# A decoder layer with attention and routed experts: the residual is added in the experts' blocks, and pads, gelus, loads and row stores are put in another order

## Chip, cores and metric

The kernel runs on one core of one Trainium2 chip, in one launch. The metric is the device time in microseconds (us). Three runs of the kernel before took 670.54, 672.20 and 676.65 us, so the median is 672.2 us.

## What is computed

The input `x` has 32 rows of 128 tokens of width 128; a second input, the context, has 32 rows of 120 tokens. All arithmetic shown is in float32. The layer is cut here to what matters:

```python
x = layernorm(x + attn(x, x, x, sa_weights, causal=True),  ln1_g, ln1_b)    # 16 heads of width 8
x = layernorm(x + attn(x, ctx, ctx, ca_weights, causal=False), ln2_g, ln2_b)
# mixture of experts: 4096 tokens, 8 experts, the two best of each token
probs = softmax(xf @ router_w + router_b)
topw, topi = top_k(probs, 2);  topw = softmax(topw)
combine = zeros((T, 8)).at[arange(T)[:, None], topi].add(topw)
h = gelu(einsum('td,edf->etf', xf, w1) + b1)        # 128 -> 512, for every expert
eo = einsum('etf,efd->etd', h, w2) + b2             # 512 -> 128
x = layernorm(x + einsum('etd,te->td', eo, combine), ln3_g, ln3_b)
```

With e the exponential of the gap between the two best probabilities (second minus best), the two weights of a token are 1/(1+e) and e/(1+e).

## The kernel before

**Attention.** A unit is one row of `x` in one of the two attentions, so there are 64 units; `ORDER` lists them, and a group is four rows. The loop over slots n runs from -11 to 66, and each engine has its own program for a slot, in four quarters u = 0 to 3. In slot n PE computes the plain scores of unit n+4 (L658, for the row maximum that DVE takes at L947) and the transposed scores of unit n (L665, for the exponential at L832). The products with the values (L687) of unit n-1 and the small products behind them follow. Float32 operands are cut into three bfloat16 parts; keys and queries of a group are projected (L602, L609), split over ACT, DVE and POOL (L801 to L815, L1006, L1011, L1140, L1144), stored to DRAM and loaded back in another layout into `k_pack` and `q_pack` (L516, L520), a ring of five buffers. Two stretches of 32 partitions of each `k_pack` buffer are set to ones first, by DVE at L936. The projections of the first group run in slots -11 to -9, and the first plain scores in slot -4. Constants come from POOL (L1087 to L1117, with the two zeroed value tiles at L1099), and all weights of both attentions are loaded in slot -11 at L554 by SP, whose program is in order.

**Norms.** After the fourth row of a group POOL computes the deviation with a power (L1150 to L1155), ACT normalises (L855) and POOL multiplies and adds the gain rows (L1172, L1177). The last group is finished behind the loop by `Closing` (L1219).

**Routing.** Four `Router` objects choose the two experts of each token: the first for tiles 0 to 11 (slots 44 to 55), the second for tiles 12 to 19 (slots 57 to 63), the third and fourth for the last 8 and 4 tiles, behind the attention. Each has logits on PE, an exponential on ACT, `choose_best`, `choose_second`, `places` and `weigh` on DVE (L230 to L287), a second exponential on ACT for the gap (L202), and row stores on POOL (L304), two indirect DMAs a tile, into regions of `rows_dram` that belong to the experts. A stored row holds 128 values, an id and a share of weight. The second router's stores are issued in slots 60 to 63, two tiles a slot. POOL waits for the last of them at the end of the attention (L1214), before all engines pass a barrier.

**Experts.** 39 blocks of 256 rows are worked through. The first 12 ("early") need only rows of the first 20 tiles; the other 27 ("late") need the table that DVE makes from all counts (L1601 to L1616), the pads that SP stores behind each expert's rows (L1392), and the fourth router's stores. For a block PE transposes the rows (`turn`, L1443), multiplies with w1 (`up`, L1453) and with w2 (`down`, L1463); ACT applies the gelu (L1522). DVE adds b2 (L1589) and multiplies by the share (L1598); POOL scatters the result rows (L1691 early, L1698 late) with ids that DVE copied (`where`, L1581). In the body of block j PE runs turn(j+2), up(j+1), down(j). Late rows come into two buffers `x_rows` (L1389); the load of block j waits until the share of block j-2 has been copied (L1388).

**End.** SP waits for all scatters, and loads both results of every token (L1423). For each of 8 groups PE adds three terms with products by the identity (x2 at L1503, the two results at L1505 and L1506), DVE takes moments (L1649 to L1656), POOL the power (L1716), ACT normalises (L1559), DVE multiplies by the gain (L1667), POOL adds (L1722) and SP stores (L1426).

## Time and profile before

| what | value |
| --- | --- |
| median of 3 runs | 672.2 us |
| profiled execution, own time | 676.79 us |
| its span | 675.0 us |
| mean granted clock of TensorE | 0.872 |
| PE busy | 550.7 us (82%) |
| DVE / ACT / POOL busy | 377.1 / 369.2 / 373.4 us |
| chain that ended last | POOL 10%, issue 9%, DMA 5%, PE 4% |
| busiest PE lines | L665 107.8, L658 107.2, L1463 79.0, L1453 75.9 us |

The span runs from the first to the last instruction of the profiled execution; the own time beside it is that execution's whole time, and it lies above the median of the three runs. PE is busy for most of the span, but a busy PE at a granted clock of 0.50 gets half as much done as one at 1.00. So the busy shares have to be read stage by stage beside the clock. Every engine works through its program in order; a wait stands with the instruction that it held up.

### The profile page before, as it was taken

What the parts mean: (1) busy time and instruction counts of PE and PEld (TensorE: products, weight loads), DVE (VectorE), ACT (ScalarE), POOL (GpSimd) and SP (SyncE); (2) the same over time, 40 slices, a digit from 0 to 9 for tenths busy, and PEclk for the clock granted to TensorE, in tenths of its full rate; (3) what the DMA queues carried; (4) which work ended last, traced back from release to release, by engine and by line L of the source; (5) the groups of instructions that cost most, each with busy time, mean ns of one, the idle gap of its engine ahead of it and who ended that gap; (6) DMA issues with size and microseconds to landing.
All of it is one profiled execution on the core that took longest, in us unless ns stands there. A gap on an engine that the chain in (4) does not pass through costs nothing. (4 is left out here: it accounts for less than half of the span.)

```text
span 675.0 us, 17748 instructions
## 1 busy us (share of the span) xinstructions
PE 550.7 (82%) x6028; PEld 401.5 (59%) x6067; DVE 377.1 (56%) x1106; ACT 369.2 (55%) x823; POOL 373.4 (55%) x521
## 2 busy tenths in 40 slices
PE   3698998788888987888888778747888999999490
PEld 1245554555655555556565456536788999999230
DVE  7745666566766675765775547525552434343182
ACT  2216676676776686676666557424844444444052
POOL 4206766765448356464338752663377377755274
PEclk9557999899998998999667876767889999999795
DMA  4964564766777688758544420106445555553542
GB/s 124 268 151 107 160 140 120 162 162 156 137 183 169 124 183 233 150 124 165 94 117 122 134 72 3 38 29 163 106 131 163 140 162 155 158 149 102 177 143 73
DMA packets 128165, 91.95 MB, mean 136 GB/s; under 512 B 26360, under 2 KB 117752, under 8 KB 128088
## 3 DMA queue, kind: packets, MB, share of 16 engines
q1 hardware_dynamic: 123544, 81.56, 50.7%
q0 software_dynamic: 4544, 9.38, 4.1%
q8 instruction: 46, 0.75, 0.5%
q14 instruction: 31, 0.25, 0.1%
HBM read 52.14 MB, written 38.24 MB: 134 GB/s over the span
## 5 line engine op out<-in xcount | busy, mean ns | idle before, releaser
L947 DVE TENSOR_REDUCE row_max<-bank 128x4 f32<-128x512 f32 (+1 forms) x256 | 166.8, 669 | 137.5 <-PE bank L658 132.1
L832 ACT ACTIVATE probs<-bank 128x512 f32<-128x512 f32 (+1 forms) x256 | 148.8, 594 | 64.4 <-PE bank L665 60.2
L658 PE MATMUL bank<-k_pack,q_pack 48*128 48x128 bf16 (+1 forms) x1024 | 107.2, 234 | 25.8 <-issue 8.1
L1125 POOL TENSOR_SCALAR_AFFINE_SELECT probs<-probs 128x512 f32<-128x512 f32 x128 | 80.3, 635 | 71.1 <-ACT probs L832 70.6
L658 PEld LDWEIGHTS bank<-k_pack,q_pack 48*128 48x128 bf16 x1024 | 63.8, 101 | 87.0 <-issue 72.5
L665 PE MATMUL bank<-q_pack,k_pack 50*128 50x128 bf16 (+1 forms) x1024 | 107.8, 237 | 0.4 <-ACT probs L832 0.4
L1522 ACT ACTIVATE hidden<-bank,b_all 128x256 f32<-128x256 f32 x156 | 64.8, 472 | 64.0 <-PE bank L1453 63.1
L1463 PE MATMUL bank<-w_all,hidden 128*128 x624 | 79.0, 282 | 7.9 <-ACT hidden L1522 7.1
L1463 PEld LDWEIGHTS bank<-w_all,hidden 128*128 128x128 f32 x624 | 78.1, 198 | 10.6 <-issue 8.8
L1453 PE MATMUL bank<-x_t,w 128*128 128x256 f32 x312 | 75.9, 387 | 0.0
L1698 POOL DMA_INDIRECT result_dram<-result,where x54 | 51.7, 958 | 35.1 <-DVE result L1598 23.8
L665 PEld LDWEIGHTS bank<-q_pack,k_pack 50*128 50x128 bf16 (+1 forms) x1024 | 69.7, 122 | 2.3 <-issue 0.8
L1453 PEld LDWEIGHTS bank<-x_t,w 128*128 128x128 f32 x312 | 57.8, 196 | 6.6
L1589 DVE TENSOR_TENSOR plain<-bank,b_all 128x256 f32<-128x256 f32 x39 | 16.6, 425 | 69.1 <-PE bank L1463 66.2
L687 PE MATMUL bank<-probs,v_ext_cross 120*32 120x128 f32 x1024 | 41.8, 314 | 7.5 <-DVE summed_cross L987 5.0
L649 PE MATMUL bank<-mask,ident_b 128*128 128x512 bf16 x90 | 38.8, 431 | 4.8 <-DMA q_pack<-q_dram 4.7
L687 PE MATMUL bank<-probs,v_ext_self 128*32 128x128 f32 x1024 | 36.2, 284 | 3.9 <-DVE summed_self L987 1.5
L687 PEld LDWEIGHTS bank<-probs,v_ext_cross 120*32 120x32 f32 x1024 | 31.4, 125 | 13.3 <-issue 5.6
L1140 POOL TENSOR_TENSOR k_parts<-k_res,k_parts 128x512 bf16<-128x512 f32 (+1 forms) x16 | 18.0, 1127 | 38.0 <-ACT k_parts L806 38.0
L844 ACT ACTIVATE values<-bank 128x256 f32<-128x256 f32 x64 | 24.5, 383 | 26.2 <-PE bank L687 26.2
L694 PE MATMUL bank<-ident,values 128*128 128x128 f32 x128 | 31.2, 329 | 9.1 <-ACT values L844 8.9
L1133 POOL CAST max_parts<-row_max 128x32 bf16<-128x32 f32 x32 | 6.8, 211 | 47.9 <-DVE row_max L947 47.9
(333 smaller groups left out, 991.0 us busy)
## 6 DMA issues: line engine op xcount, KB each, us to landing
q_pack<-q_dram SPq DMA_DIRECT2D x64, 192.0 KB, 4.8
w<-in_L_xattn_e_w SPq DMA_DIRECT2D x39, 256.0 KB
q_dram<-q_parts SPq DMA_DIRECT2D x16, 384.0 KB, 3.2
k_pack<-k_dram SPq DMA_DIRECT2D x32, 192.0 KB, 4.2
k_pack<-k_dram SPq DMA_DIRECT2D x32, 180.0 KB, 3.9
q_dram<-q_parts SPq DMA_DIRECT2D x16, 256.0 KB, 3.7
f_y<-result_dram SPq DMA_DIRECT2D x16, 256.0 KB, 6.1
x_rows<-rows_dram SPq DMA_DIRECT2D x27, 130.0 KB
```

The source lines that it names most:

```text
L649: nc.tensor.matmul(bank[:], ident_b[:], mask[:].rearrange("p h k -> p (h k)"), start=True, stop=False)
L658: mm = nc.tensor.matmul(bank[:, i * keys_n:(i + 1) * keys_n], q_pack[r0:r0 + ROWS, r_n, a, j_n * SQ:(j_n + 1) * SQ], k_pack[r0:r0 + ROWS, ...
L665: mm = nc.tensor.matmul(t_bank[u % 2][0:keys, i * SQ:(i + 1) * SQ], k_pack[r0:r0 + ROWS + SHIFT, r, a, j * keys:(j + 1) * keys], q_pack[r0 ...
L687: mm = nc.tensor.matmul(o_bank[k % 2][32 * j:32 * j + 32, SQ * side:SQ * (side + 1)], flat[:, at:at + 32], probs[0:keys, k % 2, PROB_SLOT[ ...
L694: mm = nc.tensor.transpose(o_bank[k % 2][:, 256 + 128 * side:384 + 128 * side], values[:, k % 2, side], ident[:])
L832: nc.scalar.activation(probs[0:keys, n % 2, 4 * u:4 * u + 4].rearrange("p h q -> p (h q)"), t_bank[u % 2][0:keys, :], ACT.Exp, scale=SCORE ...
L947: v.tensor_reduce(row_max[:, h % 2, j, NAT_SIDE[u], 4 * (u // 2):4 * (u // 2) + 4], n_bank[u % 2][:, 0:4 * keys].rearrange("p (h k) -> p h ...
L1125: gp.affine_select(out=p, in_=p, compare_op=ALU.is_ge, fill=0.0, base=0, pattern=[[0, 4], [1, SQ]], channel_multiplier=-1).then_inc(select ...
L1453: nc.tensor.matmul(hb[2 * i + c // 2][:, c % 2 * BLK:(c % 2 + 1) * BLK], w1[r][:, c * 128:(c + 1) * 128], xt[i][:], start=True, stop=True) ...
L1463: mm = nc.tensor.matmul(yb[i][:, a * D:(a + 1) * D], hid[i][:, c, a * 128:(a + 1) * 128], w2[:, bass.ds(e, 1), c, :].rearrange("p a d -> p ...
L1522: nc.scalar.activation(hid[i][:, c, :], hb[2 * i + c // 2][:, c % 2 * BLK:(c % 2 + 1) * BLK], ACT.Gelu, bias=b1[:, bass.ds(e, 1), c]).then ...
L1698: gp.indirect_dma_start(result_dram, bass.IndirectOffsetOnAxis(ap=where[r][:, a:a + 1], axis=0), res[r][:, a, :], None).then_inc(placed[r] ...
```

## The change

The edits fall into five parts.

1. **Start.** DVE's ones move to POOL, over all 128 partitions of a `k_pack` buffer (two buffers ahead of the slots, three in slot -7); POOL's zeroed value tiles move to slots -4 and -3. ACT runs one exponential of a column before anything else. Fourteen of SP's loads leave slot -11 for slots -2 to 2, and the loads of the third x group and the first context group go to the place where later groups have theirs. PE runs 14 products of 512 columns in slot -4 ahead of the first scores, whose result nobody reads.
2. **Slots 60 to 64.** The second router's `places` is cut in two (`tile_starts` in quarter (60, 0), the rest and `weigh` in (60, 2)), its stores are put at eight listed quarters up to slot 64, DVE does the gain rows of the group that closes at unit 59, and the wait for the stores moves from POOL to the head of SP's program for the experts (and to POOL ahead of its own stores there).
3. **First twelve blocks.** The third router is finished on DVE ahead of block 0; the fourth's steps come a block earlier. POOL computes e to the power of the gap. ACT runs a gelu of one column ahead of block 0 and again in block 1, behind the fourth router's exponential. The zeroing of the pads moves to block 2, the large pad store to block 8.
4. **Blocks.** The shares of a token sum to 2 (the factor 0.5 in `weigh`), and each block adds its own rows to its result: the sum of a token's two results is twice the wanted sum, and the last norm has 4 times its epsilon. Late rows come into four buffers, and the load of block j waits for the result of block j-4. In late blocks turn(j+2) follows up(j+1). The copy of the shares is gone.
5. **End.** Two products a group instead of three; variance, power and offset are taken for the groups (0), (1, 2), (3, 4), (5, 6), (7).

```diff
+    def power_gap(self, e):
+        pool = self.nc.gpsimd
+        self.await_(pool, "gap_done", 1)
+        pool.tensor_tensor(self.w1["egap"][:], e, self.w1["gap"][:], ALU.pow).then_inc(self.sems["gap_exped"], 1)
...
-    def places(self, counts):
+    def tile_starts(self, counts):
...
+        self.starts = ahead[now]
+
+    def places(self):
+
+        v, w8, link = self.nc.vector, self.w8, self.link
+        link(v.tensor_tensor(w8["pos"][:], w8["within"][:], self.starts[:], ALU.add))
...
-        self.link(v.tensor_scalar(w1["den"][:], w1["egap"][:], 1.0, None, ALU.add))
+        self.link(v.tensor_scalar(w1["den"][:], w1["egap"][:], 1.0, 0.5, ALU.add, ALU.mult))
...
+    LAST_SCORED = UNITS - LEAD - 4
+    SECOND_STORES = ((60, 3), (61, 1), (61, 3), (62, 1), (63, 1), (63, 3), (64, 1), (64, 3))
...
-            into.append((tile[k][:], t[f"L0_xattn_{p}_{w}"]))
+            (rest_loads if (k, w) == (CROSS, "wv") else into).append((tile[k][:], t[f"L0_xattn_{p}_{w}"]))
...
+    REST_AT, REST_SLOTS, WARM = -2, 5, 14
...
-                    sp.dma_start(dst, src).then_inc(late_in, 16)
-                load_x(2)
-                load_context(0)
+                    sp.dma_start(dst, src).then_inc(early_in, 16)
             for i, kind, g in groups_at(TURN_AT, n + 3):
-                if kind == SELF and g > 2:
+                if kind == SELF and g >= 2:
                     load_x(g)
-                if kind == CROSS and g > 0:
+                if kind == CROSS:
...
+            if REST_AT <= n < REST_AT + REST_SLOTS:
+                for dst, src in rest_loads[n - REST_AT::REST_SLOTS]:
+                    sp.dma_start(dst, src).then_inc(rest_in, 16)
...
+                for i in range(WARM):
+                    nc.tensor.matmul(n_bank[i % 2][:], ident_b[:], mask[:].rearrange("p h k -> p (h k)"), start=True, stop=True)
...
+        act.wait_ge(ident_done, 2)
+        nc.scalar.activation(exp_seen[:], ident[:, 0:1], ACT.Exp)
         act.wait_ge(first_in, FIRST_LOADS)
         for n in SLOTS_:
-            if n == 0:
-                act.wait_ge(late_in, LATE_LOADS)
+            if n == 7:
+                act.wait_ge(rest_in, REST_LOADS)
...
-        def ones(r):
-            for r0 in (32, 96):
-                v.memset(k_pack[r0:r0 + 32, r].rearrange("p a t -> p (a t)"), 1.0).then_inc(k_ones, 1)
...
+        def last_gain(l, g):
+            x = x2_all[:, GB * g:GB * (g + 1), :]
+            over = lambda tile: tile[:].unsqueeze(1).to_broadcast([128, GB, D])
+            dve.wait_ge(z_done, l + 1)
+            v.tensor_tensor(x, x, over(ln_g_rows[CROSS]), ALU.mult).then_inc(gain_done, 1)
+            dve.wait_ge(gain_done, l + 1)
+            v.tensor_tensor(x, x, over(ln_b_rows[CROSS]), ALU.add).then_inc(x2_done, 1)
...
-                r2.places(counts_early)
+                r2.tile_starts(counts_early)
+            if (n, u) == (60, 2):
+                r2.places()
...
+        def values_frame(kind):
+
+            gp.memset(v_ext[kind][:].rearrange("p b h w -> p (b h w)"), 0.0).then_inc(pool_step, 1)
+            pool.wait_ge(pool_step, 2 + kind)
             gp.memset(v_ext[kind][:].rearrange("p b h w -> p (b h) w")[:, :, 24:25], 1.0).then_inc(v_zeroed, 1)
...
+        def ones(r):
+            gp.memset(k_pack[:, r].rearrange("p a t -> p (a t)"), 1.0).then_inc(k_ones, 1)
...
-            if 60 <= n < 64 and u in (1, 3):
-                second_router.scatter([2 * (n - 60) + u // 2])
-
+            if (n, u) in SECOND_STORES:
+                second_router.scatter([SECOND_STORES.index((n, u))])
+
+        ones(0)
+        ones(1)
         for n in SLOTS_:
+            if n == -7:
+                for r in range(2, RING):
+                    ones(r)
+            if n in (-4, -3):
+                values_frame(n + 4)
...
-        second_router.await_(pool, "scattered", 16 * TOPK * GB * (SECOND_TILES // GB))
...
-    xr = two("x_rows", [128, NT2, ROW])
+    xr = [sb(f"x_rows{r}", [128, NT2, ROW]) for r in range(4)]
...
+    BATCHES = ((0,), (1, 2), (3, 4), (5, 6), (7,))
...
-                wait(sp, share_done, j - EARLY - 1)
-                sp.dma_start(xr[i][:], rows_dram[bass.ds(at, BLK)].rearrange("(a p) r -> p a r", p=128)).then_inc(x_in[i], 16)
+                if not (isinstance(n, int) and j < EARLY + 4):
+                    sp.wait_ge(res_done, j - 3)
+                sp.dma_start(xr[r][:], rows_dram[bass.ds(at, BLK)].rearrange("(a p) r -> p a r", p=128)).then_inc(x_in[r], 16)
...
-                if is_block(n, r, 4):
+                if is_block(n, r, 8):
...
+            early_router.await_(sp, "scattered", 16 * TOPK * SECOND_TILES)
...
-                    if not is_last(*follower(n, r)):
+                    if is_early(n, r):
                         turn(*follower(*follower(n, r)))
-                    if is_block(n, r, 1):
-                        third.counts()
-                    if is_block(n, r, 3):
-                        wait(pe, plain_done, 2)
-                        fourth.counts()
                     up(*follower(n, r))
+                    if not (is_early(n, r) or is_last(*follower(n, r))):
+                        turn(*follower(*follower(n, r)))
                 if is_block(n, r, 0):
-                    fourth.logits(0)
+                    third.counts()
                     fourth.await_(pe, "shift_done", 1)
                 if is_block(n, r, 1):
                     third.await_(pe, "counts_read", 1)
+                if is_block(n, r, 2):
+                    wait(pe, plain_done, 2)
+                    fourth.counts()
...
-            up(0, 0)
             pe.wait_ge(closing.done, 1)
             fourth.turn(0)
+            up(0, 0)
+            third.await_(pe, "shift_done", 1)
+            fourth.logits(0)
...
-                nc.tensor.matmul(hb[g % BUFS][:], ident[:], flat(x2_all[:, GB * g:GB * (g + 1), :]), start=True, stop=False)
                 pe.wait_ge(f_in[g], 16 * TOPK)
-                nc.tensor.matmul(hb[g % BUFS][:], ident[:], flat(y[g][:, 0]), start=False, stop=False)
+                nc.tensor.matmul(hb[g % BUFS][:], ident[:], flat(y[g][:, 0]), start=True, stop=False)
...
-                    third.exp_gap()
+                    fourth.exp_logits()
+                    nc.scalar.activation(gelu_seen[:], closing.minus_half[:, 0:1], ACT.Gelu)
                     fourth.copy_rows(0, 0)
                     fourth.copy_rows(0, 1)
-                if j == 3:
-                    fourth.exp_gap()
...
+            third.exp_logits()
             copy_first(0)
             copy_first(1)
-            third.exp_logits()
+            fourth.copy_turned(0)
+            nc.scalar.activation(gelu_seen[:], closing.minus_half[:, 0:1], ACT.Gelu)
             for g in range(THIRD_GROUPS):
                 third.copy_rows(g, 0)
-            fourth.copy_turned(0)
-            fourth.exp_logits()
...
-                    op = v.tensor_scalar(into[:, a], plain[i][:, a], part[:, a:a + 1], None, ALU.mult)
+                    op = v.scalar_tensor_tensor(into[:, a], plain[i][:, a], rows[:, a, SHARE:SHARE + 1], rows[:, a, 0:D], ALU.mult, ALU.add)
...
-                    third.places(counts_third)
-                    third.weigh()
-                if is_block(n, r, 1):
                     fourth.choose_best()
                     fourth.choose_second()
+                if is_block(n, r, 1):
+                    fourth.tile_starts(count_all)
+                    fourth.places()
+                    fourth.weigh()
                 if is_block(n, r, 2):
-                    fourth.places(count_all)
-                    fourth.weigh()
+                    v.memset(pad[:, :, :, 0:D], 0.0).then_inc(consts, 1)
+                    v.memset(pad[:, :, :, SHARE:ROW], 0.0).then_inc(consts, 1)
...
-            v.memset(pad[:, :, :, 0:D], 0.0).then_inc(consts, 1)
-            v.memset(pad[:, :, :, SHARE:ROW], 0.0).then_inc(consts, 1)
             third.choose_best()
             fourth.shift_logits()
             third.choose_second()
+            third.tile_starts(counts_third)
+            third.places()
+            third.weigh()
...
+            for b in range(len(BATCHES)):
+                more = BATCHES[b + 1] if b + 1 < len(BATCHES) else ()
+                for g in more[:1]:
                     moments(g)
-                if 1 <= g <= G:
-                    offset(g - 1)
-                if g >= 2:
-                    gain(g - 2)
+                offset(b)
+                for g in more[1:]:
+                    moments(g)
+                if more:
+                    variance(b + 1)
+                for g in BATCHES[b]:
+                    gain(g)
...
-            third.scatter(range(THIRD_TILES))
+            early_router.await_(pool, "scattered", 16 * TOPK * SECOND_TILES)
+            third.scatter(range(GB))
+            fourth.power_gap(closing.euler[:, 0:GB])
+            third.scatter(range(GB, THIRD_TILES))
...
+            def deviation(b):
+                pool.wait_ge(ve_done, b + 1)
+                gp.tensor_tensor(span(rs, b), span(ve, b), span(mh, b), ALU.pow).then_inc(rs_done, 1)
```

## Rows read from the trace of the kernel before

**Rows 1.** Stages: us; PE, PEld, DVE, ACT, POOL busy; clock, DMA, GB/s.

```profile
26.80:58.30 31.50, 29.71 (x147) 14.03 (x150) 16.70 (x29) 8.36 (x15) 8.00 (x12) 0.50 0.67 170
519.50:626.30 106.80, 106.80 (x744) 100.53 (x744) 41.04 (x166) 46.74 (x112) 67.07 (x70) 1.00 0.52 144
```

**Rows 2.** Timeline of the start: start, length, engine, line, operation, wait.

```profile
4.55 1.79 POOL L1099 MEMSET v_ext_cross<- 128x2048 f32 x1
...
5.08 1.28 ACT L795 ACT_TABLE_LOAD   x1 [4.95 <-PE bank L590]
...
9.19 0.69 ACT L801 ACTIVATE k_parts<-bank,bk_self 128x512 bf16<-128x512 f32 x1 [2.23 <-PE bank L602]
...
12.49 1.76 DVE L936 MEMSET k_pack<- 32x2048 bf16 x1 [0.48 <-issue]
...
12.82 0.43 SPq L554 DMA_DIRECT2D ln_b_col<-in_L_xattn_ln_b  x1
...
14.29 0.75 DVE L1006 SCALAR_TENSOR_TENSOR k_res<-bank,bk_self,k_parts 128x512 f32<-128x512 f32 x1
...
17.80 1.15 POOL L1144 TENSOR_TENSOR q_parts<-q_res,q_parts 128x512 bf16<-128x512 f32 x1 [0.86 <-ACT q_parts L815]
...
26.82 0.59 PE L649 MATMUL bank<-mask,ident_b 128*128 128x512 bf16 x1 [4.71 <-DMA q_pack<-q_dram]
```

**Rows 3.** Timeline of the first score products, the same columns.

```profile
29.50 0.61 PE L658 MATMUL bank<-k_pack,q_pack 48*128 48x128 bf16 x4
...
30.14 0.69 DVE L947 TENSOR_REDUCE row_max<-bank 128x4 f32<-128x512 f32 x1 [0.21 <-PE bank L658]
```

**Rows 4.** Timeline of units 60 to 63.

```profile
426.11 1.94 PE L687 MATMUL bank<-probs,v_ext_cross 120*32 120x128 f32 x32 [4.58 <-DVE summed_cross L987]
...
441.64 0.24 POOL L1150 TENSOR_SCALAR var_eps<-mean_var 128x4 f32<-128x4 f32 x1
...
443.63 0.88 ACT L855 ACTIVATE x_all<-summed_cross,offset,rstd 128x128 f32<-128x128 f32 x2 [4.00 <-POOL offset L1155]
```

**Rows 5.** Timeline of the experts' first twelve blocks.

```profile
473.60 3.78 PE L1463 MATMUL bank<-w_all,hidden 128*128 x16 [5.27 <-ACT hidden L1522]
...
482.70 1.09 POOL L304 DMA_INDIRECT rows_dram<-third_rows,third_slot  x1 [20.55 <-DVE third_rows L287]
...
485.36 0.96 POOL L304 DMA_INDIRECT rows_dram<-third_rows,third_slot  x1 [0.30 <-issue]
...
495.69 0.16 DVE L1606 CAST pad_row<-pad_at 1x8 int32<-1x8 f32 x1
...
511.56 1.72 SPq L1394 DMA_DIRECT2D rows_dram<-pad  x2
...
517.15 0.40 SPq L1389 DMA_DIRECT2D x_rows<-rows_dram  x1
...
519.50 0.44 PE L1443 MATMUL bank<-ident,x_rows 128*128 128x128 f32 x2 [2.15 <-DMA x_rows<-rows_dram]
```

**Rows 6.** Timeline of a late block; then DMA issues: KB each, us to landing.

```profile
564.34 0.38 PE L1443 MATMUL bank<-ident,x_rows 128*128 128x128 f32 x2
...
565.42 0.48 DVE L1598 TENSOR_SCALAR result<-plain,share 128x128 f32<-128x128 f32 x2 [0.34 <-DVE plain L1589]
...
566.28 1.95 PE L1463 MATMUL bank<-w_all,hidden 128*128 x16
...
first_x<-rows_dram SPq DMA_DIRECT2D x12, 130.0 KB, 2.8
...
f_y<-result_dram SPq DMA_DIRECT2D x16, 256.0 KB, 6.1
```

**Rows 7.** Costliest groups of 639 to 667: busy us, mean ns, idle before.

```profile
L1716 POOL TENSOR_TENSOR f_rs<-f_ve,minus_half 128x4 f32<-128x4 f32 x8 | 10.8, 1351 | 14.2 <-DVE f_ve L1656 13.7
...
L1722 POOL TENSOR_TENSOR f_out<-f_zg,f_b 128x512 f32<-128x512 f32 x8 | 10.1, 1260 | 1.3 <-DVE f_zg L1667 1.3
...
L1503 PE MATMUL bank<-x_all,ident 128*128 128x512 f32 x14 | 7.1, 592 | 0.0
```

152 lines of the change are left out of this document (78 added, 74 removed).

## Prediction

> **What bounds the kernel now.** I read the busy time by stage first, because a busy PE means little without its clock. Two stages of it stand here [rows 1]. From 26.8 to 58.3 us PE is busy 29.71 of 31.50 us at a granted clock of 0.50, which is its lower level, 1.2 GHz. From 519.5 to 626.3 us, with most of the late expert blocks, it is busy 106.80 of 106.80 us at 1.00: there the array itself is the limit. A block has 26 PE instructions, so 744 of them are 28.6 blocks, 3.73 us each. The change takes no product out of these blocks, so it must win elsewhere: in the start, in slots 60 to 64, in the first twelve blocks, and in the end. The timelines of these four show waits, and I go through them in order.
>
> **Start.** The first key part is ready at 9.19 + 0.69 = 9.88 us, but DVE takes the rest only at 14.29, behind memsets of `k_pack`, and SP is busy with loads until 12.82 + 0.43 = 13.25 [rows 2]. Both block the same step, so one wait of 14.29 - 9.88 = 4.4 us goes. The table load of 1.28 us ahead of ACT's first copy goes as well [rows 2], which makes 5.7. I take 5.4, since first weights could hold back a little; the bounds are 4.0 and 6. POOL's last query part then ends near 13.5 instead of 17.80 + 1.15 = 18.95, and the trip through DRAM until the first mask product at 26.82, 7.9 us, stays. POOL pays for the ones: five memsets of 2048 columns at some 1.79 us [rows 2]. Two take the time of the value tiles that are moved away; three (5.4 us) stand in slot -7 ahead of the second group's parts, which POOL had to do only from 27 us on in the old order. The value tiles (3.6 us) are hidden in slots -4 and -3. SP issues 14 loads of 0.43 us, 6.0 us, in slots -2 to 2 ahead of later packs; spread over five slots of 3 us or more I cost them at nothing, and at up to 6 us if a pack was just in time.
>
> **The clock.** The 14 products run where PE waited 4.71 us for `q_pack` [rows 2]. At the lower level one takes up to 0.59 us [rows 2], so 14 take at most 8.3, of which 4.7 lie in the wait: between 0 and 3.6 us of delay, and I take 0.8. If they bring the higher level of 2.4 GHz and it stays, a quarter of a slot, now 1.08 us (mask and four products, 0.61 us for the four [rows 3], overlapping), falls to the 0.69 us of DVE's maximum [rows 3], say 0.72. Sixteen quarters give 16 x 0.36 = 5.8 us. The other 14 us up to 58.3 are larger products and chains through ACT, DVE and DMA; half of PE's time there would be 7, and I take 2 of them. That is 7 us net. The bounds are half of all the PE time there, 14.9 us, and a loss of 3.6. Late next is DVE, and behind it the packs of later groups.
>
> The Trainium skill, page "TensorE: Matmul & The Clock Gate", section "Part 1: The HAM clock gate", says that the array is throttled by default and that sustained matmul work lifts the throttle. By that rule the 94% busy stretch would have been lifted without help, and the products would be worth nothing; the trace speaks against this reading, with 0.50 throughout. What this leaves open is whether such work keeps the level that it did not reach.
>
> **Slots 60 to 64.** PE waits 4.58 us for DVE's residual, which stands behind the whole of `places` and `weigh` [rows 4]. With these cut in two I take half of it, 2.3. Then POOL: a store costs 0.96 + 0.30 = 1.26 us [rows 5], twelve of them stand ahead of the deviation at 441.64, and ACT waits 4.00 us for it at 443.63, with the last unit's exponentials behind it [rows 4]. Now eight stand ahead. That is 5.0 us earlier, less 0.6 for the later start of the stores: 4.4. ACT gets there 2.3 earlier, so POOL still decides, and the term is 4.4 us, between 0 and 4.58 + 4.00 = 8.6. Late next are POOL's eight remaining stores (10.1 us), which end about with the rest; the wait for their landing now holds only SP and POOL. The gain rows on DVE cost two operations at most as long as POOL's 1.26 [rows 7], where DVE has nothing else to do.
>
> **First twelve blocks.** PE stands still at 519.50 for the first late rows [rows 5]. Their load hangs on SP: pad row numbers at 495.69, eight small pads with block loads between them until 511.56 + 1.72 = 513.28, the load at 517.15, landed 2.35 us later. So the late blocks begin 23.7 us behind the fourth router's counts. These come a block earlier (3.7 us), the first `down` loses some of its wait of 5.27 us because the gelu no longer waits for the fourth router (I take half, 2.6), and two of four later table loads of 1.28 go (2.6). Against it stands the pad memset, now in the way: 3840 columns, by DVE's 1.76 for 2048 an estimate of 3.3 us; and DVE waits for a power that POOL does behind eight stores, 1 us by my order of events. That leaves 4.6. POOL's 24 stores begin some 8 us before 482.70 and are not the gate. But PE would now wait some 8 us for the rows instead of 2.15 and restart at the lower level; a `down` at it took 3.78 us against 1.95 [rows 5, 6], so I subtract 1.6. The term is 3 us, bounds -2 and 6.
>
> **Late blocks.** The joined residual makes DVE's two operations (0.48 us together [rows 6]) somewhat longer, and the share copy goes; DVE is busy 41 of 107 us [rows 1]. Zero, within 0.2 us a block. The new wait matters more: the load of block j needs the result of block j-4. That result ends at 565.90; the turn which needs the load comes, with turn behind up, at 564.34 + 3.73 + 1.73 = 569.8 [rows 6]. The load may take 3.9 us, and takes 2.35 [rows 5] or 2.8 [rows 6]. So 1.1 us at least are left, and I take zero.
>
> **End.** POOL's powers and additions, 10.8 + 10.1 = 20.9 us, and PE's three products a group set the pace of 639 to 667 [rows 7]. PE loses a third of its work. Five powers instead of eight save 3 x 1.35 = 4.1 us if a power costs the same for eight columns as for four, and 0 if it goes by columns. No row shows the wider one: I take the middle, 2 us, also because the first group of a pair now waits for its mate.
>
> **Sum.** 5.4 + 7 + 4.4 + 3 + 2 = 21.8 us. Against the profiled execution's own 676.8 us that is 655.0. It stands 4.6 above the median of 672.2, so on the median the forecast is 651 us.
>
> **Rivals.**
> - *The higher level does not come, or is lost again in the first slots* (chance 0.28). For it: the same scores at 94% busy did not lift it. Against it: rows at 1.00 in the late blocks show that dense products keep it. The clock term goes from +7 to about -1: 659 us.
> - *New waits swallow the middle* (0.13): DVE's memset and the power behind the stores hold the counts, POOL's last stores hold the attention. Terms three and four (7.4 us) go: 658, and 666 together with the case above.
> - *The change does not do what it says* (0.04): the automatic table loads come back around the small gelus, or a power on POOL costs ACT's price several times over. Two loads and 1 us: 655.
> - *Slower* (0.04): the loads of late rows land too late. If they need 6.1 us, as the `f_y` loads do in a queue of large loads [rows 6], each second block waits 6.1 - 3.9 = 2.2 us (the load hangs on a result two turns before it, so a wait serves two blocks): over 24 blocks 27 us, and 678 us. It decides from a landing of 3.9 us, and eats the whole gain at 5.7. Against it: 2.35 and 2.8 measured for the same 130 KB.
>
> **Numbers.** The forecast has 0.51. Its own range, from the smaller bounds of its terms, is 643 to 658. The cases up to 664 join it, and below it the wider ends of clock and slots, so the range is 642 to 664. I take 1% (6.7 us) as what can be told from no change. The forecast and the first three rivals lie below 665.5 but for the double case: faster 0.91, same 0.06, slower 0.03.
>
> **What would show it.** First mask product after the warm ones near 21.5 us, with DVE's first rest of keys by 10. Granted clock 1.00 from there to 58, and the second attention unit's value products 12 us earlier than now. The deviation for ACT some 4 us earlier against the slots. Last pads 17 us behind the counts, PE's wait for late rows longer than 2.15. Late blocks at 3.73 us each with no wait for `x_rows`. Fewer than 25.5 us from the first moments to the last addition. I am wrong if the clock reads 0.50 before 58 us, if blocks take over 3.8 us, or if a power of eight columns costs over 2.7.

## The result, and the profile after

The changed kernel takes 665.51 us in the median of 20 runs (659.20 to 669.29), the kernel before 672.72 (665.79 to 677.05, 20 runs): a ratio of 0.9893, 95% interval 0.9869 to 0.9917. It is faster by 7.2 us, or 1.1%, and the forecast of 651 us, its range of 642 to 664 and its gain of 21.8 us all promised more. Two later comparisons of the unedited changed kernel gave 0.9876 (0.9828 to 0.9924) and 0.9938 (0.9903 to 0.9973). The ratios come from the fast runs alone and are not quotients of the medians beside them.

The profiled execution of the changed kernel took 665.04 us, its span is 663.2 us at a mean granted clock of 0.887. It stands at its own median, while that of the kernel before stood 4 us above its own. The page after, its line of the clock in 40 slices of 16.6 us:

```profile
span 663.2 us, 17659 instructions
...
PEclk9779999999998997999767875857979999999686
```

The start, timeline of PE and DVE (start, length, engine, line, operation, wait), against [rows 2]:

```profile
8.70 0.75 DVE L1031 SCALAR_TENSOR_TENSOR k_res<-bank,bk_self,k_parts 128x512 f32<-128x512 f32 x1 [8.59 <-ACT k_parts L820]
...
16.32 4.30 PE L775 MATMUL bank<-mask,ident_b 128*128 128x512 bf16 x14
21.39 0.39 PE L667 MATMUL bank<-mask,ident_b 128*128 128x512 bf16 x1 [0.77 <-DMA q_pack<-q_dram]
```

DVE takes the rest of the first keys (what their first bfloat16 part leaves) at 8.70 instead of 14.29, and the first mask product behind the warm ones comes at 21.39 instead of 26.82. This part is as forecast. Then the stretches that follow (columns as in [rows 1]):

```profile
22.00:24.00 2.00, 1.47 (x12) 0.64 (x10) 1.86 (x3) 0.48 (x1) 0.00 (x0) 1.00 1.25 170
24.00:26.00 2.00, 1.46 (x10) 0.74 (x11) 1.79 (x4) 0.15 (x1) 1.77 (x2) 0.85 1.22 184
26.00:34.00 8.00, 8.00 (x39) 3.76 (x38) 4.39 (x7) 0.60 (x1) 1.78 (x4) 0.50 1.00 274
34.00:42.00 8.00, 7.06 (x23) 2.67 (x22) 3.33 (x5) 1.69 (x3) 1.15 (x1) 0.50 0.60 120
42.00:44.00 2.00, 2.00 (x19) 0.99 (x17) 1.03 (x3) 0.69 (x1) 0.18 (x1) 0.89 1.26 175
...
507.00:609.00 102.00, 102.00 (x708) 95.11 (x709) 42.15 (x137) 45.02 (x108) 61.45 (x64) 1.00 0.52 147
```

The level that the products brought (1.00, the upper one) is gone at 26 us: the column of the clock reads 0.85 and then 0.50 until 42 us. In the last row the late blocks stand as before, PE busy in all of 102 us.

The end of the attention and the crossing into the experts' stage, timeline of POOL, PE and ACT, against [rows 4]:

```profile
414.87 1.93 PE L705 MATMUL bank<-probs,v_ext_cross 120*32 120x128 f32 x32 [2.68 <-DVE summed_cross L1004]
...
429.81 0.88 ACT L874 ACTIVATE x_all<-summed_cross,offset,rstd 128x128 f32<-128x128 f32 x2 [2.02 <-POOL offset L1187]
...
438.84 0.80 PE L721 MATMUL bank<-wo_cross,heads_t 128*128 128x128 f32 x2 [0.37 <-ACT heads_t L868]
444.02 1.94 PE L168 MATMUL bank<-ident,x_all 128*128 128x128 f32 x8 [4.39 <-PEq L1811]
...
439.44 0.96 POOL L315 DMA_INDIRECT rows_dram<-early_rows,second_slot  x1 [0.30 <-issue]
444.03 0.24 POOL L1275 TENSOR_SCALAR closing_var_eps<-closing_mean_var 128x4 f32<-128x4 f32 x1 [3.63 <-POOLq L1811]
```

Both waits of [rows 4] are shorter, 2.68 for 4.58 us and 2.02 for 4.00. But PE, done at 439.64, now stands 4.39 us at the border of the two stages, which all engines must reach. What it waits for is POOL, with its last store at 439.44 + 0.96 = 440.40, and 3.63 us later the next stage begins.

In the kernel before, the border came at the same distance behind POOL, there behind its gain rows, which end at 450.45 + 1.26 = 451.71:

```profile
450.45 1.26 POOL L1177 TENSOR_TENSOR x_all<-x_all,closing_add 128x512 f32<-128x512 f32 x1
455.36 0.24 POOL L1233 TENSOR_SCALAR closing_var_eps<-closing_mean_var 128x4 f32<-128x4 f32 x1 [3.65 <-POOLq L1747]
```

PE and DVE were done later, at 453.45 and 454.33, but they need less to cross: in a run below the next stage began 0.34 us behind DVE. In the kernel before it began 1.03 us behind DVE in this profile and 1.76 in the second, while behind POOL it was 3.65 us in both. So POOL set the border there as well.

The first twelve blocks, timeline of SP and PE, against [rows 5]:

```profile
480.72 0.39 SPq L1448 DMA_DIRECT2D rows_dram<-pad  x1
483.24 2.17 SPq L1442 DMA_DIRECT2D rows_dram<-pad  x2
486.46 0.40 SPq L1428 DMA_DIRECT2D first_x<-rows_dram  x1
...
493.42 0.69 PE L1492 MATMUL bank<-ident,first_x 128*128 128x128 f32 x2 [6.03 <-DMA first_x<-rows_dram]
493.91 3.14 PE L1502 MATMUL bank<-x_t,w 128*128 128x256 f32 x8
...
506.94 0.44 PE L1492 MATMUL bank<-ident,x_rows 128*128 128x128 f32 x2 [0.65 <-DMA x_rows<-rows_dram]
```

PE stands still for 6.03 us at block 9 and takes up the next `up` at the lower level, 3.14 us instead of the 1.89 of its neighbours. The load that it waits for was issued at 486.46, behind the pad stores, and these behind the memset of the pad (SP waited 6.5 us for it). It also took 6.9 us to land, where the loads of the late rows took 2.3 in the median: a pad store of 910 KB had been issued at 480.72, small pads and weights beside the load, and the DMA engines were busy throughout (DMA share 1.23 from 484 to 488 us, 1.16 from 488 to 492). In the two other profiles of this kernel the same load took 4.6 and 4.4 us, and PE stood still for 3.71 and 3.51. With a landing of 2.3 us PE would have waited some 1.4 us in the first of them, an estimate (486.46 + 2.3, against 493.42 - 6.03). The late landing is thus the larger part of this stall; which of the transfers beside it is to blame, no run here shows.

The end, timeline of POOL and PE, against [rows 7]:

```profile
643.50 2.02 POOL L1779 TENSOR_TENSOR f_rs<-f_ve,f_mh 128x8 f32<-128x8 f32 x1 [2.47 <-DVE f_ve L1708]
645.49 2.48 POOL L1785 TENSOR_TENSOR f_out<-f_zg,f_b 128x512 f32<-128x512 f32 x2
647.94 1.01 POOL L1779 TENSOR_TENSOR f_rs<-f_ve,f_mh 128x4 f32<-128x4 f32 x1
...
636.62 2.08 PE L1555 MATMUL bank<-f_y,ident 128*128 128x512 f32 x2 [3.04 <-ACT f_z L1608]
```

A power of eight columns takes 2.02 us, and of four 1.01. POOL now waits 2.47 us for DVE between the additions, and PE 3.04 us for a free bank; in [rows 7] PE's L1503 had no idle time. In the kernel before POOL went from the first addition to the sixth without a pause, one power and one addition a group:

```profile
654.22 1.47 POOL L1716 TENSOR_TENSOR f_rs<-f_ve,minus_half 128x4 f32<-128x4 f32 x1
655.66 1.26 POOL L1722 TENSOR_TENSOR f_out<-f_zg,f_b 128x512 f32<-128x512 f32 x1
```

### The profile page after: what moved, and what is told of

It reads as the page before. It is cut to its first block and busy times, and to the rows that moved or that the text cites. A ratio compares the mean times of both kernels' runs of the same rounds, so it can differ in the third digit from the quotient of the medians.

```text
span 663.2 us, 17659 instructions
## 1 busy us (share of the span) xinstructions
PE 543.8 (82%) x6026; PEld 395.2 (60%) x6065; DVE 362.8 (55%) x1065; ACT 365.6 (55%) x822; POOL 380.2 (57%) x525
## 5 line engine op out<-in xcount | busy, mean ns | idle before, releaser
L676 PE MATMUL bank<-k_pack,q_pack 48*128 48x128 bf16 (+1 forms) x1024 | 104.5, 229 | 27.8 <-ACT probs L851 10.7
L676 PEld LDWEIGHTS bank<-k_pack,q_pack 48*128 48x128 bf16 x1024 | 62.1, 100 | 86.4 <-issue 69.0
L683 PE MATMUL bank<-q_pack,k_pack 50*128 50x128 bf16 (+1 forms) x1024 | 106.2, 234 | 0.4 <-ACT probs L851 0.4
L1512 PE MATMUL bank<-w_all,hidden 128*128 x624 | 76.3, 276 | 1.7 <-ACT hidden L1572 1.5
L1512 PEld LDWEIGHTS bank<-w_all,hidden 128*128 128x128 f32 x624 | 73.4, 192 | 3.1 <-issue 2.7
L863 ACT ACTIVATE values<-bank 128x256 f32<-128x256 f32 x64 | 24.5, 383 | 26.5 <-PE bank L705 26.3
L667 PE MATMUL bank<-mask,ident_b 128*128 128x512 bf16 x90 | 36.9, 410 | 2.0 <-DVE row_max L964 0.8
L705 PEld LDWEIGHTS bank<-probs,v_ext_self 128*32 128x32 f32 x1024 | 28.5, 116 | 9.1 <-issue 5.8
```

Of the source, the lines that this page charges most:

```text
L667: nc.tensor.matmul(bank[:], ident_b[:], mask[:].rearrange("p h k -> p (h k)"), start=True, stop=False)
L676: mm = nc.tensor.matmul(bank[:, i * keys_n:(i + 1) * keys_n], q_pack[r0:r0 + ROWS, r_n, a, j_n * SQ:(j_n + 1) * SQ], k_pack[r0:r0 + ROWS, ...
L683: mm = nc.tensor.matmul(t_bank[u % 2][0:keys, i * SQ:(i + 1) * SQ], k_pack[r0:r0 + ROWS + SHIFT, r, a, j * keys:(j + 1) * keys], q_pack[r0 ...
L705: mm = nc.tensor.matmul(o_bank[k % 2][32 * j:32 * j + 32, SQ * side:SQ * (side + 1)], flat[:, at:at + 32], probs[0:keys, k % 2, PROB_SLOT[ ...
L1512: mm = nc.tensor.matmul(yb[i][:, a * D:(a + 1) * D], hid[i][:, c, a * 128:(a + 1) * 128], w2[:, bass.ds(e, 1), c, :].rearrange("p a d -> p ...
```

## How far one execution differs from the next

The stretches below run from one event to the next in the traces: first row maximum, first exponentials of slots 2 and 60, first power of the experts' stage, first turn of the late rows (block 12), gelu of block 38, first and last final addition. All in us, one profiled execution a column.

```
                        before  b0     b2     after  again  third
first row maximum        27.98  27.78  27.72  22.14  21.69  21.57
to slot 2                34.80  29.52  32.20  30.61  32.69  31.85
slot 2 to 60            356.96 353.37 350.23 357.66 355.23 353.34
slot 60 to experts       36.24  36.25  38.31  34.25  34.33  34.32
experts to block 12      63.51  63.78  63.61  62.29  61.44  60.74
block 12 to gelu 38     101.98 101.98 103.50 102.33 102.33 102.68
to first addition        25.76  26.52  26.51  24.47  25.72  24.17
first to last addition   17.88  17.88  17.89  19.59  19.75  19.63
span                    675.02 666.98 669.89 663.25 663.09 658.22
```

"b0" is the kernel before once more, "b2" that kernel with an edit at slots 60 to 64 (below), "again" and "third" are the changed kernel once more.

**The changed kernel again.** 

> The changed kernel once more, unedited, as the measure of how far two executions of one program differ. Theory A (the stretch from slot 2 to slot 60, which both kernels share, varies by 2 to 5 us from execution to execution with the phases of the clock): this stretch, 357.66 us in the first profile of the changed kernel, differs here by over 1.5 us, while the start (first row maximum 22.14), the stretch from slot 60 to the experts' stage (34.25) and the late blocks stay within 0.5 us; ratio 0.984 to 0.992. Rival B (the executions agree): within 1 us everywhere.

**The kernel before again.** 

> The kernel before once more, unedited, for a second profile of it. Theory A (its first profiled execution, 4 us above its median, was a slow one in the stretches that both kernels share): the sum of the stretches from slot 2 to 60 and from the counts to the first late turn, 356.96 + 63.51 us there, is 2 to 6 us shorter here; first row maximum at 28 and the stretch from it to slot 2 at 34.8 within 1.5 us. Rival B (the profile was typical and the difference lies outside these stretches): both sums within 1 us of the first.

**The changed kernel a third time.** 

> The changed kernel unedited, beside the combined version. Theory A: ratio to before 0.986 to 0.992; slot 2 between 52 and 55 us, the stretch from slot 2 to 60 between 353 and 359 us. Rival B (the combined version's gain is the chip's or the day's): this one is within 0.4% of the combined version.

Measured: 664.22 us (median of 6 runs; before 671.11), 668.75 us (one run) and 663.71 us (12 runs; before 669.40). Theory A in the main, with two misses: the stretch from the first row maximum to slot 2 in the kernel before, expected to repeat, fell from 34.8 to 29.5 us, and the last ratio, 0.9938, is above its range. The sum of the two stretches named for the kernel before came out 3.3 us shorter. What the three show: the stretch from slot 2 to 60, in which the two kernels do the same work, reads anything from 350 to 358 us, and the one before it anything from 29.5 to 34.8. The second profile of before has its clock back at 45 us and not at 58:

```profile
28.00:44.00 16.00, 15.54 (x67) 6.57 (x67) 8.64 (x13) 2.22 (x5) 2.33 (x4) 0.50 0.69 167
44.00:46.00 2.00, 2.00 (x15) 0.95 (x13) 1.59 (x3) 0.34 (x2) 0.00 (x0) 0.81 1.03 246
46.00:58.00 12.00, 11.57 (x149) 6.46 (x148) 8.93 (x17) 8.45 (x16) 8.34 (x13) 1.00 0.82 211
```

So the 30 us at the lower level, from which the forecast took its clock term [rows 1], were one execution's and not the kernel's. The other stretches repeat within some tenths of a us to 1.5 us, and there the two kernels can be told apart.

## Experiments: the clock at the start

**Without the 14 products.** Edit:

```
-    REST_AT, REST_SLOTS, WARM = -2, 5, 14
+    REST_AT, REST_SLOTS, WARM = -2, 5, 0
```

> The changed kernel without its 14 products ahead of the first scores (they leave no result). Theory A (the products bring TensorE to its upper level, which is lost again at 26 us, so they are worth 4 us and not 7): the granted clock reads 0.50 from 14 to at least 42 us, the exponentials of slot 2 come at 56 to 58 us instead of 52.75, and the time stands 3 to 5 us above the changed kernel, a ratio to the kernel before of 0.994 to 0.997. Rival B (VectorE and the transfers set the pace of the first slots whatever the clock): slot 2 moves by less than 1.5 us and the ratio stays at 0.988 to 0.991.

Measured: 660.1 us (6 runs), ratio 0.9824 (0.9766 to 0.9883). Slot 2 came at 51.94 us, 0.8 us sooner than with the products, so neither theory holds as written: A has the clock wrong too. It reads 0.50 only until 39 us:

```profile
22.00:38.00 16.00, 15.06 (x67) 6.56 (x66) 8.87 (x13) 1.60 (x3) 3.56 (x5) 0.50 0.88 183
38.00:40.00 2.00, 2.00 (x12) 0.77 (x10) 0.95 (x2) 0.69 (x1) 0.00 (x0) 0.67 0.59 174
40.00:52.00 12.00, 10.91 (x142) 6.64 (x145) 8.94 (x17) 8.12 (x16) 7.76 (x12) 1.00 1.00 237
```

The scores alone bring the level here, PE busy 15.06 of the 16 us ahead of it. With the products the level comes first, goes, and returns at 42 us (47 and 44 us in the two other profiles). Slot 2 comes at about the same place both ways.

**The 14 products in the kernel before.** They stand behind the wait for the constants in slot -8, as in the changed kernel; nothing else is edited.

> The kernel before with nothing but the 14 products ahead of the first scores. Theory A (the products bring the level only for as long as TensorE then has enough to do; what they win in the first quarters they lose by their own length): granted clock at 1.00 during them, back at 0.50 within 10 us of the first score product, and slot 2 within 1.5 us of 62.78. Rival B (the products set a level that stays until slot 2, as the forecast had it): slot 2 at 53 to 57 us. Rival C (the change of the start order, not the products, brings the level earlier): the clock stays at 0.50 until 58 us as before.

Measured: 675.71 us (one run). Granted clock 1.00 from 22 to 28 us, 0.50 from 28 to 48, and slot 2 at 58.77 us, which is 31.8 us behind the first row maximum, against 34.8, 29.5 and 32.2 without them. The clock is A's; slot 2 lies 4 us before 62.78, but this bound was taken from the slowest of the three executions of before. Against 57.30 and 59.93 of the other two the products gave nothing.

**The mask product twice.** Edit, in `scores`, before the mask product (the first result is overwritten):

```
+                    for _ in range(FILL if n < 0 else 0):
+                        nc.tensor.matmul(bank[:], ident_b[:], mask[:].rearrange("p h k -> p (h k)"), start=True, stop=True)
```

> The changed kernel with each mask product of the slots before 0 issued twice (the first of the two is overwritten). Theory A (the upper level is lost at 26 us because TensorE waits for VectorE between 20 and 26 us and is busy only 60 to 75% there): with 32 more products of 512 columns the granted clock stays at 1.00 beyond 26 us, slot 2 comes 2 to 6 us earlier than 52.75 us, ratio to before 0.980 to 0.986. Rival B (the level falls at its time whatever TensorE does there): the clock falls near 26 us again, and the added products at the lower level cost up to 0.4 us each where TensorE is the limit: slot 2 0 to 6 us later, ratio 0.989 to 0.998.

Measured: 659.99 us (6 runs), ratio 0.9821 (0.9754 to 0.9889), slot 2 at 48.42 us. Theory A holds: the clock stays.

```profile
24.00:26.00 2.00, 1.68 (x12) 0.78 (x14) 1.40 (x3) 0.18 (x1) 1.74 (x2) 1.00 1.16 264
26.00:34.00 8.00, 7.38 (x49) 3.22 (x50) 5.53 (x8) 0.97 (x2) 1.82 (x4) 1.00 0.87 249
34.00:42.00 8.00, 7.38 (x62) 3.68 (x62) 5.87 (x12) 3.85 (x7) 3.01 (x5) 1.00 0.87 148
```

From the first row maximum to slot 2 it took 26.3 us, against 31.7 in the mean of the changed kernel's three profiles (30.6 to 32.7): holding the level to the end is worth 5.4 us of this stretch. The whole time does not show it in this comparison. The kernel without any products, run beside it, took 660.1 us at 0.9824, the same; its one profile was an early one (clock back at 39 us, slot 2 at 51.94).

**The same, and again from slot 42 to 55.** The condition reads `if n < 0 or n >= 42`.

> The changed kernel with one more mask product (overwritten) in each quarter before slot 0 and again in each quarter from slot 42 to 55. Theory A (in the middle too the level falls because TensorE has too little to do, and a small load holds it): granted clock above 0.90 from 310 to 400 us, where it was 0.5 to 0.85, slot 56 comes at 330 us or less after slot 2 (332.4 in the changed kernel), ratio 0.970 to 0.980. Rival B (the level falls there all the same, and 56 products at 0.43 us lie on the path): slot 56 337 to 350 us after slot 2, ratio 0.990 to 1.005.

Measured: 663.85 us (6 runs), ratio 0.9852 (0.9796 to 0.9909). In the middle the level is held for a good part, but time is not won. This kernel from 330 to 370 us:

```profile
330.00:370.00 40.00, 31.99 (x469) 21.32 (x475) 26.31 (x81) 26.96 (x61) 26.42 (x35) 1.00 0.55 134
```

and the changed kernel in the same stretch:

```profile
330.00:370.00 40.00, 32.19 (x413) 24.07 (x408) 22.89 (x72) 23.51 (x54) 24.89 (x32) 0.75 0.43 110
```

The two rows don't show the same work: the filled kernel's PE time holds the products that are overwritten. So the slots are compared. Slots 48 to 54 took 39.7 us at a granted clock of 1.00, against 43.5 us at 0.76, 39.3 at 0.83 and 38.8 at 0.82 in the three profiles of the changed kernel. Slots 44 to 60 took 115.2 us against 109.3 to 112.3, and slot 56 came 332.5 us behind slot 2 (328.6 to 332.4 there). Theory A is nearly right on the clock (0.89 from 310 to 400 us, 0.75 in the changed kernel) and wrong on the time, and B's cost came only in part. One profile can't tell whether the level gave nothing here or the filling's own products took its gain back. At the start this execution shows by accident what came of a longer pause:

```profile
14.00:18.00 4.00, 3.72 (x16) 1.37 (x14) 3.40 (x3) 1.77 (x3) 4.00 (x3) 1.00 1.02 226
18.00:20.00 2.00, 0.00 (x0) 0.00 (x0) 0.72 (x2) 0.00 (x0) 2.00 (x3) 1.00 1.27 169
20.00:22.00 2.00, 1.06 (x6) 0.45 (x6) 0.00 (x0) 0.00 (x0) 1.68 (x2) 0.82 1.24 213
22.00:34.00 12.00, 11.64 (x49) 4.32 (x48) 6.19 (x9) 0.77 (x2) 3.45 (x5) 0.50 1.04 242
```

The products began earlier and at the upper level, were done in 3.19 us, and PE stood idle for 3.22 us until `q_pack` landed: the level was lost at 21.3 us, 0.4 us behind the first product of the filling. The filling did not bring it back before 35 us, and 31.4 us went by until slot 2.

## Experiments: slots 60 to 64

**The places whole again.** `r2.places()` goes back to slot 60, quarter 0.

> The changed kernel with the cut between the tiles' starts and their places taken back: both at slot 60, quarter 0, as in the kernel before; the stores keep their new quarters. Theory A (GpSimd's sixteen stores and its deviation, back to back from the moment the slots are written, end the stage together with 3.6 us of crossing into the next one): the stores begin 0.4 to 0.9 us earlier, TensorE waits 1.9 us more at slot 60, and the stretch from slot 60 to the experts' stage stays at 34.25 or gets shorter, 33.4 to 34.4 us. Rival B (TensorE's chain decides, as the forecast had it): the stretch is 1.5 to 2.3 us longer, 35.7 to 36.6.

Measured: 662.03 us (one run), the stretch from slot 60 to the experts 33.84 us. The timeline of PE:

```profile
413.13 1.94 PE L705 MATMUL bank<-probs,v_ext_cross 120*32 120x128 f32 x32 [4.58 <-DVE summed_cross L1004]
...
439.99 1.94 PE L168 MATMUL bank<-ident,x_all 128*128 128x128 f32 x8 [4.53 <-PEq L1810]
```

Theory A. The wait at slot 60 is back at 4.58 us, and the stage ends 0.4 us *earlier*, because the stores start earlier. Shortening that wait was worth less than nothing.

**The stores in their old quarters.** Edit:

```
-    SECOND_STORES = ((60, 3), (61, 1), (61, 3), (62, 1), (63, 1), (63, 3), (64, 1), (64, 3))
+    SECOND_STORES = ((60, 1), (60, 3), (61, 1), (61, 3), (62, 1), (62, 3), (63, 1), (63, 3))
```

> The changed kernel with the sixteen stores of the second router in their old quarters (twelve ahead of the deviation instead of eight); the places stay cut. Theory A (GpSimd's sum decides the end of the stage, in whatever order): ScalarE waits about 4 us instead of 2.02 for the deviation, yet the stretch from slot 60 to the experts' stage stays within 0.6 us of 34.25. Rival B (the earlier deviation is what brought the 2 us, through TensorE's chain): the stretch is 1.5 us or more longer, 35.8 to 38.

Measured: 664.84 us (one run), the stretch 36.05 us. Rival B, 1.8 us longer; ACT's wait and the border:

```profile
432.63 0.88 ACT L874 ACTIVATE x_all<-summed_cross,offset,rstd 128x128 f32<-128x128 f32 x2 [3.30 <-POOL offset L1187]
...
443.65 1.94 PE L168 MATMUL bank<-ident,x_all 128*128 128x128 f32 x8 [1.20 <-PEq L1811]
```

PE waits only 1.20 us at the border: with twelve stores ahead of the deviation the last units come last, and not POOL. POOL's last store ended at 438.07, DVE's last moments at 443.32, and the next stage began 0.34 us behind them.

**The kernel before with the cut places and the new quarters.** The gain rows stay on GpSimd.

> The kernel before with the cut places and the new quarters of the stores, but the last gain rows still on GpSimd. Theory A (GpSimd's sum decides, and what gave the 2 us is that the gain rows, 2.6 us, left it): the stretch from slot 60 to the experts' stage is 35.8 to 37, no better than 36.24 by more than 0.4 us, although TensorE waits some 1.9 us less at slot 60 and ScalarE 2 us less for the deviation. Rival B (those two waits are the path): 33.5 to 34.6 us.

Measured: 671.65 us (one run), the stretch 38.31 us, 2.1 more than before. PE at slot 60, POOL and PE at the border:

```profile
414.62 1.93 PE L693 MATMUL bank<-probs,v_ext_cross 120*32 120x128 f32 x32 [2.69 <-DVE summed_cross L993]
...
441.63 0.96 POOL L309 DMA_INDIRECT rows_dram<-early_rows,second_slot  x1 [0.30 <-issue]
447.84 0.24 POOL L1242 TENSOR_SCALAR closing_var_eps<-closing_mean_var 128x4 f32<-128x4 f32 x1 [5.25 <-POOLq L1758]
...
447.83 1.94 PE L167 MATMUL bank<-ident,x_all 128*128 128x128 f32 x8 [8.84 <-PEq L1758]
```

Theory A, beyond its range. Here POOL also waits for its stores to land, as the kernel before has it and the changed one has not: 5.25 us of crossing against 3.63. In the kernel before the gain rows stood behind the last store and hid that wait (3.65 us at the border). So the 2.1 us are 0.5 us of later stores (the first comes 7.35 us behind slot 60, against 6.83) and 1.6 us of crossing.

The three runs together: two chains end this stage, PE's through the deviation, and POOL's sum of stores, deviation and gain rows. In the kernel before POOL's was the later one already, by some 0.7 us in the first profile and 1.4 in the second (DVE's 1.03 and 1.76 us at the border, less the 0.34 that stand there when DVE comes last). Taking the gain rows (2.6 us) from POOL, with the first store 0.5 us later, makes 2.1 us, and 1.9 came. The later stores keep PE's chain from ending last instead, which costs 1.8 us where they are missing.

## Experiments: the pads

**All pads behind the load of block 11.** Both the large store and the eight small ones move from block 8 on to the end of block 11's turn on SP.

> The changed kernel with all pad stores (the large one and the eight small ones) issued behind the load of block 11 instead of from block 8 on. Theory A (the queue of SyncE stands 6.5 us behind VectorE's pad memset and then issues pads ahead of the rows of block 9, which costs TensorE 6.0 us and its clock): the wait at 487 us goes, the first turn of the late rows comes 5.5 to 8 us earlier than 506.94, and the ratio falls to 0.977 to 0.982. Rival B (the last pads must land before the late rows and come no earlier than now, so the stall moves to the first late turn): that turn stays within 1.5 us of 506.94, with a wait of over 4 us for x_rows, ratio 0.988 to 0.991.

Measured: 666.72 us (12 runs), ratio 0.9917 (0.9880 to 0.9953). The first late turn came 3.7 us earlier than 506.94, between the two theories, and as B has it with a long wait. Timeline of SP and PE:

```profile
484.50 11.00 SPq L1442 DMA_DIRECT2D rows_dram<-pad  x8
500.94 0.40 SPq L1437 DMA_DIRECT2D x_rows<-rows_dram  x1
...
503.24 0.69 PE L1490 MATMUL bank<-ident,x_rows 128*128 128x128 f32 x2 [6.88 <-DMA x_rows<-rows_dram]
```

The stall at block 9 is gone and stands at block 12, 6.88 us long. Eight small pads keep SP for 11.0 us, and the late rows' load must wait until they have landed. From the start of the experts' stage to block 12 it took 60.4 us against 60.7 to 62.3 in the unedited kernel, at most 2 us less. Nothing of it is left at the end of the blocks: the first `up` behind the longer stall runs at the lower level (3.43 us), from block 12 to the gelu of block 38 it took 104.3 us against 102.3 to 102.7, and the two stretches together 164.6 against 163.4 to 164.6. So the chain counts, pads, late rows is the bound of this part; where PE pays for it is a matter of order.

## Experiments: the end

**Eight batches in place of five.** `BATCHES = tuple((g,) for g in range(G))`, in the new order of work.

> The changed kernel with a batch for each of the eight groups at the end, in place of pairs; two products a group stay. Theory A (a power of eight columns costs nearly two of four, so the pairs only make the first group wait for its mate and banks come free late): the stretch from the first to the last final addition falls from 19.6 to about 17.5 us and the time by 1.5 to 3 us, ratio 0.985 to 0.987. Rival B (GpSimd's own sum of powers and additions, about the same either way, is the limit): within 0.7 us of the changed kernel, ratio 0.988 to 0.990. Rival C (eight powers cost more than five as forecast): 1 to 2 us slower, ratio 0.991 to 0.993.

Measured: 668.22 us (12 runs), ratio 0.9965 (0.9934 to 0.9996): slower than any theory had it. First to last addition 24.1 us:

```profile
636.96 0.69 DVE L1718 TENSOR_TENSOR f_zg<-f_z,f_g 128x512 f32<-128x512 f32 x1 [1.49 <-ACT f_z L1608]
637.57 0.89 DVE L1698 BATCH_NORM_STATS2 f_st<-bank 128x6 f32<-128x128 f32 x4
```

In each group DVE waits 1.49 us for ACT and only then begins the next moments. The round of offset, ACT, gain and moments takes 3.62 us a group. POOL's eight powers took 8.1 us together, less than the 10.8 of [rows 7], so POOL's sum is not what costs here. The order of work on DVE is, and the pairs of the change had hidden part of it.

**The end's order of before, with two products.** Moments of g, offset of g-1, gain of g-2, one group at a time, on DVE and POOL.

> The changed kernel with the end's order of before (moments of a group, offset of the one before, gain of the one before that; single groups), with the two products a group kept. Theory A (the pairs lost because the gain stands ahead of the next moments on VectorE, so that each batch waits a whole round trip): the stretch from the first to the last final addition is 17.3 to 17.9 us instead of 19.6, the end 1 to 2.5 us sooner against the last late block, ratio 0.985 to 0.988. Rival B (two products in place of three gain here too, since TensorE was part of the limit): 16 us or less. Rival C (no difference from the pairs): 19 to 20 us.

Measured: 662.39 us (6 runs), ratio 0.9871 (0.9823 to 0.9919). First to last addition 17.88 us, to the hundredth that of before, though PE has a third less to do. Theory A; TensorE was no part of the limit there. In this order POOL again goes from the first addition to the sixth without a pause: its sum sets the pace. The whole time can't tell this kernel from the changed one (0.9876 beside it).

## Experiments: the parts together

**Combined with filling.** 18 products instead of 14, the mask twice before slot 0, places whole, pads behind block 11, the end's order of before.

> The changed kernel with 18 in place of 14 warm products, the doubled mask products before slot 0, the places whole at slot 60, the pads behind the load of block 11, and the end's order of before. Theory A (the parts add up: start 2 to 4, stage end 0.4, pads 1, end 1.8 us): 659 us or less, ratio 0.974 to 0.982. Rival B (what one part gives, the stretches behind it take back): ratio 0.984 to 0.990.

> The combined version with filling once more, beside the changed kernel on the same chip. Theory A: again at 0.974 to 0.984 of the kernel before, with the granted clock at 1.00 from the warm products to slot 2 and slot 2 at 47.5 to 49 us. Rival B (the filling holds the level only in some executions, as the kernel with filling in the middle lost it in a pause of 3.2 us ahead of the first scores): slot 2 at 52 to 54 us in this profile, ratio 0.984 to 0.990.

Measured: 656.32 us (6 runs), ratio 0.9803 (0.9730 to 0.9876), and on another chip 656.58 us (6 runs), ratio 0.9820 (0.9766 to 0.9874), where the changed kernel took 663.71. That is 7.1 us below the changed kernel and 13 to 15 below the kernel before: it beats both. Both profiles hold 1.00 from the warm products up to slot 2, which is 26.25 us behind the first row maximum in each. Theory A, both times. The pads behind block 11 gave nothing here either: from the start of the experts' stage to the gelu of block 38 it took 165.2 and 165.5 us, against 163.4 to 164.6 in the changed kernel. In the profiles the gain lies in the start (5.5 us), the end (1.8) and the crossing (0.2 to 0.6).

**Combined without products and filling.**

> The same with neither the warm products nor the doubled masks. Theory A (without them the start is as fast on the average as with 14 products alone, as one profile had it): slot 2 at 51.5 to 54 us, ratio 0.977 to 0.985, 1 to 4 us above the version with filling. Rival B (the products do matter, and the one profile was a lucky one): slot 2 at 56 to 58 us and ratio 0.983 to 0.990.

Measured: 662.64 us (6 runs), ratio 0.9888 (0.9810 to 0.9965), slot 2 at 54.8 us with the level back only at 47 us: the place of slot 2 lies between the two theories, the ratio in B's range. Beside it the version with products and filling took 6.3 us less, where the first pair (660.1 and 659.99 us) showed no difference. The profiles say that the level held all the way is worth 5 to 6 us of the start; how much of it reaches the median stays open between these two comparisons, as their intervals overlap.

## Why the prediction was wrong, point by point

**Start.** Forecast 5.4 us; the first row maximum comes at 21.8 instead of 27.8 us (three profiles each), 6.0. The step held: one wait gone, with DVE, SP and ACT all out of its way. No run takes these three apart.

**The clock.** Forecast +7; measured about 0.5, 31.7 us from the first row maximum to slot 2 in the changed kernel's three profiles against 32.2 in those of before. Two steps failed. "If they bring the higher level of 2.4 GHz and it stays": it came and did not stay, the rival of 0.28, and the clock read 0.50 before 58 us, its own sign of being wrong. And the 0.50 until 58 us, against which the gain was reckoned, was one execution's. The rates themselves were about right: where the level is held, 5.9 us come (32.2 to 26.3). The Trainium skill, page "TensorE: Matmul & The Clock Gate", section "Part 1: The HAM clock gate", has sustained activity release the throttle. By that rule the scores would lift the level without help. The five profiles of kernels without the products agree in this: it came at 58, 45 and 51 us in those of the kernel before and its variant at slot 60, at 39 and 47 us in those of the changed kernel, 18 to 32 us behind the first mask product. The forecast read one trace as speaking against the rule, and it did not: even there the level came at 58 us with nothing but this work.

**Slots 60 to 64.** Forecast 4.4; measured 1.9 (36.2 to 34.3 us). The deviation did come 4.5 us earlier, 17.4 instead of 21.9 us behind slot 60, but it does not end the stage. The step that failed is "POOL's eight remaining stores (10.1 us), which end about with the rest": they were named as late next and priced at nothing. They end last, with 3.6 us of crossing behind them, and POOL's sum ended the stage before the change as well. The 2.3 us taken at slot 60 were worth nothing, and the 1.9 us that came are those of the gain rows, which the forecast had only as a cost on DVE.

**First twelve blocks.** Forecast 3; measured 2.1 (63.6 to 61.5 us), within the bounds. The gate, the last pads, was the right one. The pads' row numbers are known 36.4 to 37.1 us into the stage, against 39.4 and 39.7 in the kernel before: 2.3 to 3.3 us earlier, forecast 4.6. Of the stall, forecast at some 8 us ahead of the late rows, 6.03 + 0.65 us came (3.71 + 2.58 and 3.51 + 2.12 in the other profiles), and its place was not foreseen. It falls at block 9, since the loads of blocks 9 to 11 stand behind the pads in SP's queue and land late, beside pads and weights.

**Late blocks.** Forecast 0; measured +0.35 to +0.7 in 26 blocks. No wait for `x_rows` there, and the slower rival did not come. What the few tenths come from is open.

**End.** Forecast 2; measured about -0.3: the way to the first addition is 1.5 us shorter (26.3 to 24.8), the additions stretch by 1.8. The power was sized about right: of eight columns it took 1.65 to 2.02 us, between the 1.35 and 2.7 of the forecast, and POOL's powers fell from 10.8 to 7.7 us. The step that failed is that POOL's sum still sets the pace. It did in the kernel before and does in its order of work, but the new order, with the gain ahead of the next moments on DVE, makes DVE, ACT and POOL wait for one another.

**Sum.** 6.0 + 0.5 + 1.9 + 2.1 - 0.5 - 0.3 = 9.7 us came instead of 21.8. The medians of the three comparisons say 7.2, 6.9 and 5.7, their ratios 7.2, 8.3 and 4.2. The stretch from slot 2 to 60 is 1.9 us longer in the three profiles of the changed kernel than in those of before (355.4 against 353.5, "b2" among them), which would bring the sum to 7.8, but it scatters by 8 us, and whether those 1.9 us are real stays open. The step onto the median failed too: the profiled execution's 4.6 us above it were taken off the sum, while its slow stretch up to slot 2 had already been counted as gain.

## What to carry to other kernels

A wait that is removed is worth only the distance to the chain that ends next; price that chain to its last instruction, with the crossing into the next stage. Before a gain is built on the clock of a stretch, read that stretch in several executions. If TensorE is to be warmed, fill the waits of the thin work behind it too: here the level was gone within a few us without that. Batching operations on one engine can pay only if no other engine's next step is queued behind the batch. And a load that PE waits for has to be read twice, by when it is issued and by how long it takes to land.

## What the runs showed of the hardware

- The upper level returned 13 us apart in two executions of one program (at 45 and 58 us in the kernel before). In the one filled execution in which PE paused for 3.22 us behind the products it was lost; in the three that held it the pause was 0.57 to 0.92 us.
- In slots 48 to 54 a granted clock of 1.00, held by filling, bought nothing that one profile shows: 39.7 us, against 39.3 and 38.8 us at 0.83 and 0.82 in two unfilled ones, and 43.5 at 0.76 in the third.
- A power on GpSimd of eight columns took 1.65 to 2.02 us, of four 1.01 to 1.47; an indirect store 0.96 and 0.30 us between two. The crossing between two stages took 3.6 us behind POOL's last work, 5.2 us where POOL had to see its last store land, and 0.3 us behind DVE's.
- A load of 130 KB, issued among pad stores and weight loads, took 4.4 to 6.9 us to land, against 2.3 in the median of the late rows' loads of the same size.
